# A fused two-layer attention and expert kernel: integers by ScalarE's conversion, bf16 transposes, fp32 first slices of M, new bank and work orders, other forms in the router

**Trace summary.** The page is one execution under the profiler, slowest core; times in us unless marked ns, Lnnn a source line. Parts: engine busy times, 40 slices in busy tenths (PEclk is TensorE's granted clock), DMA queues, the critical chain, the costliest instruction groups (busy, mean ns, idle before and its releaser), DMA issues.

```text
span 120.4 us, 1797 instructions
## 1 busy us (share of the span) xinstructions
PE 107.9 (90%) x625; PEld 89.1 (74%) x625; DVE 78.7 (65%) x216; ACT 66.2 (55%) x120; POOL 77.4 (64%) x78
## 2 busy tenths in 40 slices
PE   5798795797799999996598999999999999999991
PEld 5686563476696889865386799998888888888890
DVE  0379999999788915549789643644405786687431
ACT  4444784579884377444284959559847332444100
POOL 3247549557749596699906869799999852466000
PEclk9999999999679999999999999999999999999999
DMA  2899999983950000200000000000000000000242
GB/s 83 262 302 364 418 415 418 408 335 68 400 237 0 5 3 0 87 0 0 0 0 0 0 8 0 0 3 5 0 0 0 0 0 0 0 0 5 87 174 87
DMA packets 4185, 12.57 MB, mean 104 GB/s; under 512 B 592, under 2 KB 848, under 8 KB 3664
## 3 DMA queue, kind: packets, MB, share of 16 engines
q1 hardware_dynamic: 4176, 12.45, 27.7%
HBM read 11.40 MB, written 1.05 MB: 103 GB/s over the span
## 4 chain that ended last, share of the span: by engine, by line
PE 62%; DVE 25%; DMA 4%; ACT 2%; issue 2%; POOL 1%; SPq 1%; DVEq 0%; POOLq 0%
PE bank L956 12%; PE bank L958 12%; PE bank L957 12%; PE bank L1034 5%; DVE st L665 4%; DMA wq<-in_wq 4%; PE bank L1113 3%; PE bank L1117 3%; PE bank L1114 3%; DVE wq_l L644 2%; DVE qt L698 2%; ACT y L484 2%; DVE wk_l L644 2%; PE bank L1051 2%; PE bank L1050 2%
## 5 line engine op out<-in xcount | busy, mean ns | idle before, releaser
L310 POOL TENSOR_TENSOR rstd<-ve,mhalf 128x2 f32<-128x2 f32 (+2 forms) x11 | 8.2, 742 | 20.2 <-DVE ve L674 18.5
L741 DVE TENSOR_TENSOR yT_l<-bank,yT_h 128x512 fp32r<-128x512 f32 x12 | 8.0, 689 | 11.3 <-ACT yT_h L490 11.3
L484 ACT ACTIVATE y<-res,nmr,rstd 128x512 f32<-128x512 f32 x12 | 9.4, 811 | 7.3 <-DVE nmr L737 7.3
L490 ACT CAST yT_h<-bank 128x512 fp32r<-128x512 f32 x12 | 6.7, 588 | 6.5 <-PE bank L1034 6.5
L334 POOL TENSOR_TENSOR cT_l<-cT,cT_h 128x512 fp32r<-128x512 f32 x8 | 10.1, 1286 | 0.0
L334 POOL TENSOR_TENSOR ctx_l<-ctx,ctx_h 128x512 fp32r<-128x512 f32 x8 | 10.1, 1296 | 0.0
L1034 PE MATMUL bank<-ident,y 128*128 128x128 f32 x48 | 7.7, 300 | 1.2 <-ACT y L484 1.1
L1034 PEld LDWEIGHTS bank<-ident,y 128*128 128x128 f32 x48 | 6.2, 153 | 2.7 <-ACT y L484 2.1
L665 DVE BATCH_NORM_STATS2 st<-res 128x6 f32<-128x512 f32 x12 | 8.1, 687 | 0.2
L1113 PE MATMUL bank<-yT_h,m_h 128*128 128x256 f32 x32 | 8.2, 288 | 0.0
L1114 PE MATMUL bank<-yT_h,m_l 128*128 128x256 f32 x32 | 8.0, 283 | 0.0
(11 more groups left out here) (179 smaller groups left out, 346.2 us busy)
## 6 DMA issues: line engine op xcount, KB each, us to landing
ctx<-in_ctx SPq DMA_DIRECT2D x4, 512.0 KB, 9.4
cT<-in_ctxT SPq DMA_DIRECT2D x2, 1024.0 KB, 6.0
wq<-in_wq SPq DMA_DIRECT2D x4, 256.0 KB, 5.7
wk<-in_wk SPq DMA_DIRECT2D x4, 256.0 KB, 6.1
x<-in_x SPq DMA_DIRECT2D x2, 512.0 KB, 7.9
wT<-in_wT SPq DMA_DIRECT2D x1, 1024.0 KB, 12.8
w1T<-in_w1T SPq DMA_DIRECT2D x1, 1024.0 KB, 17.1
out<-res SPq DMA_DIRECT2D x3, 256.0 KB, 2.0
```

The costliest lines, as they stand in the source:

```text
L310: nc.gpsimd.tensor_tensor(rstd[:, i:i + n], ve[:, i:i + n], mhalf[:, 0:n], ALU.pow)\
L484: nc.scalar.activation(y[t][:], res[:, t, :], ACT.Identity, bias=nmr[:, i:i + 1], scale=rstd[:, i:i + 1])\
L741: tt(yT_l[:, :, t, :], bank[t][:].rearrange("p (k t) -> p k t", k=KT), yT_h[:, :, t, :].bitcast(F32), ALU.subtract).then_inc(S["yT_lo"], 1)
```

**Old kernel.**

| | before |
|---|---|
| median of three runs (range) | 121.79 us (121.38 to 121.93) |
| the profiled execution: its own time, its span | 122.16 us, 120.4 us |
| TensorE busy (share of the span) | 107.9 us (90%) |
| TensorE weight loads | 89.1 us (74%) |
| VectorE | 78.7 us (65%) |
| ScalarE | 66.2 us (55%) |
| GpSimd | 77.4 us (64%) |
| TensorE busy, in tenths, 40 slices of 3.0 us | 5798795797799999996598999999999999999991 |
| granted TensorE clock, in tenths, the same slices | 9999999999679999999999999999999999999999 |
| mean granted clock | 0.984 |
| chain that ended last | PE 62%, DVE 25%, DMA 4%, ACT 2%, issue 2% |

**Reference program.**

```python
def fake_quant(x, scale, zp):
    q = jnp.clip(jnp.round(x / s + z), 0.0, 255.0)
    return (q - z) * s
# L0_xattn: matmul(fake_quant(x1), fake_quant(ctx))
# L0_ffn:   h = layernorm(xf @ gw1.T + gb1) * gamma + beta; gates = relu(h) @ gw2.T + gb2
#           top-2 of 8 experts, softmax of the two gates, capacity from the counts;
#           xf @ weight.T + weighted rank-16 updates of the 8 experts / 16
# L1_xattn: Q = x Wq + bq; K = ctx Wk + bk; softmax(Q K^T / sqrt(512)) @ ctx
# L1_ffn:   x @ W.T + bias + 16 weighted rank-16 updates
x = x + _L0_xattn_ref(_layernorm(x), ctx_4096, ...)
x = x + _L0_ffn_ref(_layernorm(x), ...)
x = x + _L1_xattn_ref(_layernorm(x), ctx_4096, ...)
x = x + _L1_ffn_ref(_layernorm(x), ...)
```

**Patch.**

- ScalarE writes the scaled rows and contexts as int32 (its conversion rounds); VectorE clips them, subtracts 128 and writes bf16 (`qb`, `cq`). The magic number, GpSimd's `ctx_integers` and ScalarE's unrounding go.
- The quantised rows are transposed in bf16, two tiles to a bank, with a bf16 identity, and leave it in one copy of ScalarE for each batch; before it was four fp32 tiles and four copies.
- The first slice (k = 0) of M and of the key bias is one fp32 product in place of three fp32r products, so it has no high and low part.
- The layer-0 products go to banks 7, 0, 4, 2, the column sums of both batches to bank 6, the small sums to bank 5. The second batch's integer products now stand ahead of layer norm 2's transposes on TensorE, and its rounding ahead of layer norm 2's statistics on VectorE. The row sums (`sums`) are no longer taken ahead of each tile's product but behind the first batch's products.
- Router: `iota` is copied to PSUM and read there; `gden` and the second gate are done a column at a time ([128 x 1]) in place of [128 x 4]. `fold(0)` stands whole ahead of the counts, five steps of `fold(1)` ahead of the experts' transposes.
- Layer norm 3's moments and inverse roots of tiles 0 and 1 are done one tile at a time.

```diff
-        cu = [sb(f"cu{b}", [P, CT, D]) for b in range(BATCH)]
+        cu = [sb(f"cu{b}", [P, CT, D], I32) for b in range(BATCH)]
...
+        qi = [sb(f"qi{t}", [P, D], I32, place[f"qt{t}"]) for t in range(NT)]
...
+        qb = sb("qb", [P, NT, D], BF16, place["tmp"])
...
-        aqT = [sb(f"aqT{i}", [P, KT, P], BF16, place["tmpT_h"] + i * D * 2) for i in range(2)]
+        aqT = [sb(f"aqT{b}", [P, TPB, KT, P], BF16, place[w]) for b, w in enumerate(("tmpT_h", "y3"))]
...
-        ROOTS = {LN1: 0, LN2: 2, "router": 4, LN3: 5, LN4: 7}
+        ROOTS = {LN1: (0, 0, 1, 1), LN2: (2, 2, 3, 3), "router": 4, LN3: (5, 6, 7, 7), LN4: (8, 9, 10, 11)}
...
-        AQT_BANK = (4, 5)
-        SB_BANK = (6, 0)
-        C_BANK, U_BANK = 1, 7
+        AQT_BANK, L0_BANK = 4, (7, 0, 4, 2)
+        M_ORDER = (0, 2, 1, 3)
+        SB_BANK = 6
+        U_BANK, SMALL_BANK = 5, 5
...
+        turned_b = bank[AQT_BANK][:].bitcast(BF16).rearrange("p (j k t) -> p j k t", j=TPB, k=KT)
+        c_at = bank[SMALL_BANK][:, 384:384 + KT + 1]
+        sa_at = [bank[SMALL_BANK][:, D - NT + t:D - NT + t + 1] for t in range(NT)]
...
+            pool.wait_ge(S["id_ready"], 3)
+            nc.gpsimd.tensor_copy(ident_b[:], ident[:]).then_inc(S["id_ready"], 1)
...
-            def ctx_integers(i):
-
-                b, rows = half[i]
-                pool.wait_ge(S["cr_ready"], i + 1)
-                nc.gpsimd.tensor_scalar(cq[:, b, rows], cu[b][:, rows], 1.0, -(MAGIC + MID), ALU.mult, ALU.add)\
-                    .then_inc(S["cq_ready"], 1)
...
             inverse_root(LN1, TPB)
             bias_rows(2)
             add_bias_rows(2)
-            ctx_integers(0)
-            ctx_integers(1)
             nc.gpsimd.tensor_copy(bk_l[:], bqk[:, 2, :].unsqueeze(2).to_broadcast([P, KT, P])).then_inc(S["bkbc"], 1)
             inverse_root(LN1 + TPB, TPB)
             bias_rows(3)
 
             add_bias_rows(3)
+            inverse_root(LN2, TPB)
             low("la_hi", 1, "la_lo", la_l[:], la[:], la_h[:])
-            inverse_root(LN2, TPB)
             wT_low(0)
-            ctx_integers(2)
-            ctx_integers(3)
             for k in range(1, KT):
                 wT_low(k)
...
-            inverse_root(LN3, TPB)
+            inverse_root(LN3, 1)
+            inverse_root(LN3 + 1, 1)
...
-            for k in range(KT):
+            for k in range(1, KT):
...
-                nc.scalar.activation(qt[t][:], x[:, t, :], ACT.Relu, bias=aff[:, 1, t:t + 1], scale=aff[:, 0, t:t + 1])\
+                nc.scalar.activation(qi[t][:], x[:, t, :], ACT.Relu, bias=aff[:, 1, t:t + 1], scale=aff[:, 0, t:t + 1])\
                     .then_inc(S["x_u"], 1)
...
             def m_high(m):
-                act.wait_ge(S["m_done"], m + 1)
+                act.wait_ge(S["m_done"], KT)
                 nc.scalar.activation(m_h[:, m, :], bank[m][:], ACT.Copy, scale=SCALE).then_inc(S["m_hi"], 1)
 
-            def aqT_evac(t):
-
-                act.wait_ge(S["aqT_done"], t + 1)
-                if t >= 2:
-                    act.wait_ge(S["l0_done"], t - 1)
-                nc.scalar.activation(aqT[t % 2][:], bank[AQT_BANK[t % 2]][:].rearrange("p (k t) -> p k t", k=KT),
-                                     ACT.Identity, bias=unround[:]).then_inc(S["aqT_ready"], 1)
+            def aqT_evac(b):
+
+                act.wait_ge(S["aqT_done"], b + 1)
+                nc.scalar.copy(aqT[b][:], turned_b).then_inc(S["aqT_ready"], 1)
...
 
             act.wait_ge(S["consts"], 1)
             ctx_scaled(0)
-            ctx_scaled(1)
             rows_scaled(0)
             rows_scaled(1)
+            ctx_scaled(1)
             m_high(0)
-            m_high(1)
-            act.wait_ge(S["id_ready"], 4)
             aqT_evac(0)
-            aqT_evac(1)
+            ctx_scaled(2)
+            ctx_scaled(3)
             m_high(2)
             rows_scaled(2)
             rows_scaled(3)
+            act.wait_ge(S["u_done"], 1)
+            nc.scalar.copy(u_bc[:], bank[U_BANK][:]).then_inc(S["u_sb"], 1)
+            m_high(1)
+            aqT_evac(1)
+            m_high(3)
             act.wait_ge(S["d_la"], 16)
             nc.scalar.copy(la_h[:], la[:]).then_inc(S["la_hi"], 1)
-            ctx_scaled(2)
-            ctx_scaled(3)
             act.wait_ge(S["d_wT"], 16)
             wT_high(0)
-            act.wait_ge(S["u_done"], 1)
-            nc.scalar.copy(u_bc[:], bank[U_BANK][:]).then_inc(S["u_sb"], 1)
+            wT_high(1)
             normalised(LN2, 0)
             normalised(LN2, 1)
-            aqT_evac(2)
             yT_evac(LN2, 0)
             yT_evac(LN2, 1)
-            aqT_evac(3)
-            m_high(3)
-            wT_high(1)
             for k in range(2, KT):
                 wT_high(k)
...
                 for i, (lo, raw, hi) in enumerate(((wq_l, wq, wq_h), (wk_l, wk, wk_h))):
-                    dve.wait_ge(S["wqk_hi"], 2 * k + i + 1)
+                    dve.wait_ge(S["wqk_hi"], 2 * k + i - 1)
                     tt(lo[:, k, :], raw[:, k, :], hi[:, k, :].bitcast(F32), ALU.subtract).then_inc(S["wqk_lo"], 1)
...
             def l0_round(t):
                 dve.wait_ge(S["x_u"], t + 1)
-                ts(qt[t][:], qt[t][:], QMAX, MAGIC, ALU.min, ALU.add).then_inc(S["aq_ready"], 1)
+                ts(qb[:, t, :], qi[t][:], QMAX, MID, ALU.min, ALU.subtract).then_inc(S["aq_ready"], 1)
 
             def ctx_round(i):
                 b, rows = half[i]
                 dve.wait_ge(S["ctx_u"], i + 1)
-                ts(cu[b][:, rows], cu[b][:, rows], QMAX, MAGIC, ALU.min, ALU.add).then_inc(S["cr_ready"], 1)
+                ts(cq[:, b, rows], cu[b][:, rows], QMAX, MID, ALU.min, ALU.subtract).then_inc(S["cq_ready"], 1)
 
             def m_low(m):
-                dve.wait_ge(S["m_hi"], m + 1)
+                dve.wait_ge(S["m_hi"], M_ORDER.index(m) + 1)
                 stt(m_l[:, m, :], bank[m][:], SCALE, m_h[:, m, :].bitcast(F32), ALU.mult, ALU.subtract).then_inc(S["m_lo"], 1)
...
                 dve.wait_ge(S["c_done"], 1)
-                ts(cvec[:], bank[C_BANK][:, 0:KT + 1], SCALE, None, ALU.mult).then_inc(S["c_ready"], 1)
+                dve.wait_ge(S["sa_done"], NT)
+                ts(cvec[:], c_at, SCALE, None, ALU.mult).then_inc(S["c_ready"], 1)
...
             def x1(t):
 
                 dve.wait_ge(S["base_ready"], t + 1)
                 dve.wait_ge(S["l0_done"], t + 1)
-                stt(res[:, t, :], bank[t][:], S12, res[:, t, :], ALU.mult, ALU.add).then_inc(S["x1_ready"], 1)
+                stt(res[:, t, :], bank[L0_BANK[t]][:], S12, res[:, t, :], ALU.mult, ALU.add).then_inc(S["x1_ready"], 1)
...
                 tt(yT_l[:, :, t, :], bank[t][:].rearrange("p (k t) -> p k t", k=KT),
                    yT_h[:, :, t, :].bitcast(F32), ALU.subtract).then_inc(S["yT_lo"], 1)
 
-            weights_low(0)
+            constants()
             weights_low(1)
-            constants()
             l0_stats(0)
             weights_low(2)
             dve.wait_ge(S["consts"], 1)
             l0_affine(0)
             weights_low(3)
+            l0_round(0)
+            l0_round(1)
             ctx_round(0)
             ctx_round(1)
-            l0_round(0)
-            l0_round(1)
+            m_low(0)
             l0_stats(1)
-            m_low(0)
-            m_low(1)
-            l0_affine(1)
             base(0)
             base(1)
+            l0_affine(1)
             x1(0)
             x1(1)
+            l0_round(2)
+            l0_round(3)
+            ctx_round(2)
+            ctx_round(3)
             res_statistics(LN2, 0, "x1_ready")
             res_statistics(LN2, 1, "x1_ready")
             moments((LN2 + 0, LN2 + 1))
-            row_sums(0)
-            row_sums(1)
-            l0_round(2)
-            l0_round(3)
+            m_low(2)
             rows(LN2, 0)
             rows(LN2, 1)
-            query_bias()
-            ctx_round(2)
-            ctx_round(3)
+            m_low(1)
+            base(2)
+            base(3)
+            m_low(3)
             rows_low(LN2, 0)
             rows_low(LN2, 1)
-            m_low(2)
-            m_low(3)
-            base(2)
-            base(3)
+            query_bias()
+            for t in range(NT):
+                row_sums(t)
             x1(2)
             x1(3)
             res_statistics(LN2, 2, "x1_ready")
             res_statistics(LN2, 3, "x1_ready")
             moments((LN2 + 2, LN2 + 3))
-            row_sums(2)
-            row_sums(3)
...
+            iota_at = bank[H_BANK][:, NT * HID:NT * HID + EXPERTS]
+            own.mark(nc.vector.tensor_copy(iota_at, V("iota")))
             own.need(own.n)
...
-            tt(oh[:], V("iota").unsqueeze(1).unsqueeze(1).to_broadcast([P, NT, TOP, EXPERTS]),
+            tt(oh[:], iota_at.unsqueeze(1).unsqueeze(1).to_broadcast([P, NT, TOP, EXPERTS]),
                gidx[:, :, 0:TOP].unsqueeze(3).to_broadcast([P, NT, TOP, EXPERTS]), ALU.is_equal).then_inc(S["onehot"], 1)
 
             dve.wait_ge(S["gex_ready"], 1)
```

(135 more changed lines are left out.)

**Estimate beforehand.** The prediction took TensorE as full from 40 us apart from the router, so gains came from front and router: 121.8 - 2.3 - 1.8 = 117.7 us, with 115.6 to 120.4 us in 8 cases of 10.

**After the run.** The changed kernel takes 114.78 us (median of four runs, 114.5 to 116.01), the kernel before 121.59 us beside it (120.85 to 121.93).

A forecast was written before the change was run, and what follows sets the result against it.

The forecast's parts named there:

- the front: The way to layer norm 2, where TensorE waits for other engines: the main product was to begin 2.3 us earlier.
- y: Layer norm 2's output for tile 0: no earlier, with the second contexts' rounding (1.88 us for two or more) ahead of its statistics.
- x1: Rows of the first tiles behind the first attention: about 2.5 us earlier, from M and GpSimd's lost pass together.
- The moved work: Second batch's column sums (1.0 us) and two integer products: some 3.8 us of TensorE, moved into a stretch where it waited.
- M: Weight product ahead of the front: without slice 0's low parts on VectorE ahead of slice 2's, it ends 1.5 us earlier.
- GpSimd's pass: Pass over the contexts' integers between rounding and first column sums: its 1.27 us for each half is lost.
- The router: Chain between 52 and 60 us: tiny operations save 2.2 us, about 0.3 us is given back, 1.8 us taken.
- The way to the other side: In the front: half-speed int32 rounding, y 3 us later, half clock on TensorE; about 122.8 us, slower given 0.10.

**Why the prediction was right in direction and too small.**

**The main cause** of the 6.8 us is the front, and in it the order of TensorE: the second batch's column sums and integer products moved from behind layer norm 2's transposes to ahead of them, into time in which TensorE waited for y, the output of layer norm 2. With that order put back (and with it VectorE's base of the second batch, which needs the column sums), the changed kernel took 119.8 us instead of 114.8, a cost of 4.8 us by the ratios to the kernel before (0.986 against 0.947). About 2.5 us of this is the moved work itself: with products of ones filling the reopened wait and the clock full, the two runs took 116.8 and 117.5 us. The rest came with the clock, which fell to 0.68 between 30 and 35 us. The costs of undoing single parts add up to more than the gain: 4.8 us for this order, 1.8 for the router's forms, 1.4 for GpSimd's pass over the contexts and 0.4 for the fp32 slice of M. The order put back into the quicker kernel opens a wait of 2.8 us, where the kernel before had waits of 0.66 and 0.81 us, and so loses more to the clock. These costs are prices of a part in the changed kernel, not shares of the 6.8 us; what the new order alone would give in the kernel before, with its smaller waits, no run shows.

**The step that failed** was the front's term of 2.3 us: the prediction took the main weight product to begin that much earlier, and it began 6.2 us earlier (39.67 to 33.43 us), of which 5.7 us reached the router. Of these 6.2 us, 2.1 are y, 3.3 are work that no longer stands between y and the main product, and 0.8 are the same products, part of which ran at the fallen clock before.

- **y.** The prediction held that y of tile 0 comes no earlier, since the second contexts' rounding now stands ahead of the statistics. y came 2.1 us earlier (30.43 to 28.33). The rows of the first two tiles behind the first attention (x1) ended 3.7 us earlier (27.47 to 23.78), not 2.5, and the two roundings took 1.29 us, not 1.88 or more; GpSimd had nothing to do in that time, where it had worked beside the rounding before.
- **The moved work.** The prediction put it at 3.8 us. The durations before, which overlap, add up to 3.6 us; by their starts the products take 2.6 us, before (35.57 to 38.19) as after (26.45 to 29.02). Another 0.7 us is the transposes of tile 3's quantised rows (33.06 to 33.77 before), which the changed kernel also does ahead of y and which the prediction did not count. Having put the work at 3.8 us, it took only 2.3 us for the front, because tiles 2 and 3 of layer norm 2 would limit it. They did not: the last product ahead of their transposes began at 37.35 us, at a pace of one in 0.23 us, and the transposes at 37.78, a wait of 0.2 us.
- **The clock** had no term on the gain's side. Layer norm 2's transposes and the router's first layer of tiles 0 and 1 took 1.76, 1.80 and 1.48 us before and 1.42, 1.47 and 1.34 after, 0.8 us in all; the granted clock was 0.50 from 32 to 34 us before and 1.00 after. The medians say much the same of a run in which the clock falls: of 19 runs of the kernel before, the eight with a fallen clock were 0.9 us slower than the other eleven. Of the median itself it is less: products of ones in its two waits held the clock in all ten runs and brought 121.25 to 120.96 us, a ratio of 1.001.

**M** ended 1.9 us earlier (its last four products began at 16.15 instead of 18.02), near the 1.5 forecast, but not for the reason given, that VectorE had slice 0's low parts to make ahead of slice 2's; the size came out near by luck. With the slice as three fp32r products again, low parts and all, the kernel took 115.2 us, and M's last products began at 16.55, still 1.5 us earlier than before. In the kernel before VectorE had made slice 0's low parts by 6.8 us. What stood ahead of slice 2's were slice 1's, the constants and the first statistics:

```profile
8.28 1.12 DVE L644 TENSOR_TENSOR wk_l<-wk,wk_h 128x512 fp32r<-128x512 f32 x1
...
9.40 1.17 DVE L650 TENSOR_SCALAR con<-vecs 128x2 f32<-128x2 f32 x1
...
11.44 1.28 DVE L665 BATCH_NORM_STATS2 st<-x 128x6 f32<-128x512 f32 x2
...
13.04 0.68 DVE L644 TENSOR_TENSOR wq_l<-wq,wq_h 128x512 fp32r<-128x512 f32 x1
```

After, VectorE makes the constants at 5.0 to 6.6 us, while it waits for the first high part, where it made them at 9.3 to 11.5 us, and slice 2's first low part begins at 10.25 instead of 13.04. That the constants' place is the cause is argued from this; no run moved them alone.

**GpSimd's pass** over the contexts' integers was rightly read as standing on the way to the column sums. With it put back the kernel took 116.0 us, 1.4 us more, and TensorE waited 0.91 and 1.07 us for it ahead of them.

**The router** came near the forecast: 1.8 us in the prediction (its own terms, 2.2 less 0.3, give 1.9), 1.8 us when the forms alone were put back (116.4 us), 2.2 us between the two traces. The one-hot, the gates' denominator (`gden`) and the second gate took 0.96, 1.26 and 0.99 us before, 0.21, 0.34 and 0.58 after, and 0.99, 1.27 and 0.99 with the forms back, each time with GpSimd's long subtractions beside them. The Trainium skill, "SBUF — State Buffer", section "Who interferes with whom", says that VectorE and GpSimd share a port pair as an exclusive lock, that a VectorE instruction with two SBUF inputs contends with a GpSimd instruction that reads SBUF, as does one in a two-port mode, and that one with at most one SBUF input outside these modes does not. By that rule the one-hot with iota in PSUM has one SBUF input left, and 0.99 against 0.21 us agrees. The second gate as [128 x 4] also had two SBUF inputs, and 0.99 against 0.58 us agrees. `gden` has one, and whether it ran in a two-port mode the trace does not show.

**The way to the other side**, a rounding out of int32 at half speed, did not exist: 0.65 us for each [128 x 1024], as out of fp32. Its time of 122.8 us was no sum of its own terms either: 121.8 us and 2.5 us more would be 124.3.

**What to carry to other kernels.**

When an engine of fixed order waits for a chain of other engines, find later work that needs nothing of that chain and put it ahead of the wait: here the transposes behind 2.6 us of moved products waited only 0.17 us for y. What such a move is worth depends on the wait: it was worth this much in a kernel whose other parts had also become quicker. Take the length of a group of pipelined products from its start to the start of the next group, not from the sum of durations. And undo one thing at a time: the run that put two orders back made a wait of its own, and said only that the order mattered.

**What the runs showed of the hardware.**

- The granted clock of TensorE fell in some runs of a kernel and not in others. In the kernel before, with one-column products and waits of 0.66 and 0.81 us (in the profiled run), it fell in eight of 19 runs; with twenty small products in the waits it fell in none of ten. The changed kernel's fell in one run of four. With 2.82 us of wait the clock fell in all six runs (mean 0.957 to 0.985), and with forty small products in it, still in two of four. The Trainium skill, "TensorE: Matmul & The Clock Gate", section "What's actually happening", says that the gate follows how busy the array has been recently; the runs with filling products agree in direction.
- Four fp32 products of [128 x 128] by [128 x 512] took 3.65 us (the next products began 3.1 us behind their start), twelve fp32r ones in their place about 2.9 us (5.50 to 8.36). The slower form cost nothing in the kernel's time: at full clock 114.5 to 114.95 us with it, 114.57 and 114.83 with the fp32r ones. It needs no high or low parts.
- A bf16 result out of int32 through VectorE's clip and subtraction takes as long as the fp32 form (0.65 us for 1024 columns) when GpSimd is idle; beside GpSimd's subtractions, in the run with both orders put back, two of them took 3.21 us.
